# Storing the FFN part in bf16 without x, and adding x in the attention epilogue

## The diff under test

`part_sc` and the two tiles from which it is stored become bf16. The FFN stage no longer loads x and no longer adds it: VectorE copies the transposed tile. The epilogue of each chunk loads two slices, x (float32) and the FFN part (bf16), and GpSimd makes two adds. The bf16 slice lands in a half of `vTf`, the buffer of the transposed v; so its load waits for the v transposes of the pair (`npe_vtr`), and the next pair's writes to `vTf` wait for the last add. A load of `part_sc` in `emit_prep` is left out.

```diff
-    part_sc = nc.dram_tensor("part_sc", [T, C], F32).ap()
+    part_sc = nc.dram_tensor("part_sc", [T, C], BF).ap()
...
-            ptile = st_p0.enter_context(nc.sbuf_tensor("ptile", [128, C], F32))
-            ptileb = st_p0.enter_context(nc.sbuf_tensor("ptileb", [128, C], F32))
+            ptile = st_p0.enter_context(nc.sbuf_tensor("ptile", [128, C], BF))
+            ptileb = st_p0.enter_context(nc.sbuf_tensor("ptileb", [128, C], BF))
...
-                nldx = [0, 0, 0, 0]
-                r.wait("sync", "sAC", r.cnt["sAC"])
-                nldx[0] = r.emit("sync", lambda e, t0=t0: e.dma_start(
-                    xtile[0][:, :], x_in[t0:t0 + 128, :]))
                 for tt in range(QT // 128):
                     par = tt % 2
-                    if tt + 1 < QT // 128:
-                        r.wait("sync", "sDV", prev_add[(tt + 1) % 2])
-                        nldx[tt + 1] = r.emit("sync", lambda e, t0=t0, tt=tt, p=(tt + 1) % 2:
-                                              e.dma_start(xtile[p][:, :],
-                                                          x_in[t0 + (tt + 1) * 128:
-                                                               t0 + (tt + 2) * 128, :]))
...
-                    r.wait("vector", "sSY", nldx[tt])
                     r.wait("vector", "sGP", prev_dma[par])
-                    ndv_tt = r.emit("vector", lambda e, p=par, wpt=wpt: e.tensor_tensor(
-                        ptile2[p][:, :], wpt[:, :], xtile[p][:, :], ALU.add))
+                    ndv_tt = r.emit("vector", lambda e, p=par, wpt=wpt:
+                                    e.tensor_copy(ptile2[p][:, :], wpt[:, :]))
...
+            fslice = [vTf[:, 0:1024], vTf[:, 1024:2048]]
...
-                h = 2 * p + hip
-                r.wait("sync", "sGC", state["ngp_add"][par])
-                state["nsy_part"][par] = r.emit(
-                    "sync", lambda e, h=h, sq=sq, par=par: e.dma_start(
-                        xtile[par].ap().rearrange("p (i d) -> p i d", i=16),
-                        part_sc.rearrange("(s i pp) c -> s pp i c", i=16, pp=128)
-                        [sq][:, :, h * 64:(h + 1) * 64]))
...
                 nld = r.emit("sync", lambda e, h=h, sq=sq, par=par: e.dma_start(
                     xtile[par].ap().rearrange("p (i d) -> p i d", i=16),
+                    x_in.rearrange("(s i pp) c -> s pp i c", i=16, pp=128)
+                    [sq][:, :, h * 64:(h + 1) * 64]))
+                r.wait("sync", "sPE", state["npe_vtr"])
+                nld2 = r.emit("sync", lambda e, h=h, sq=sq, par=par: e.dma_start(
+                    fslice[par].rearrange("p (i d) -> p i d", i=16),
                     part_sc.rearrange("(s i pp) c -> s pp i c", i=16, pp=128)
                     [sq][:, :, h * 64:(h + 1) * 64]))
                 r.wait("gpsimdc", "sAC", nac_ep)
-                r.wait("gpsimdc", "sSY", nld)
+                r.wait("gpsimdc", "sSY", nld2)
+                r.emit("gpsimdc", lambda e, par=par, stg=stg: e.tensor_tensor(
+                    stg[:, :], stg[:, :], xtile[par][:, :], ALU.add))
                 state["ngp_add"][par] = r.emit(
                     "gpsimdc", lambda e, par=par, stg=stg: e.tensor_tensor(
-                        stg[:, :], stg[:, :], xtile[par][:, :], ALU.add))
+                        stg[:, :], stg[:, :], fslice[par], ALU.add))
...
                 r.wait("tensor", "sAC", state["nac_ep"])
+                r.wait("scalar", "sGC", max(state["ngp_add"]))
+                r.wait("sync", "sGC", max(state["ngp_add"]))
...
+                state["npe_vtr"] = r.cnt["sPE"]
```

More of the change, by code:

```diff
@@ L696, in build_program @@
                      "pcons": [0, 0], "nac_qk": 0, "nsy_part": [0, 0], "ngp_add": [0, 0],
-                     "nst_a2": [0, 0], "pA_free_ac": [0, 0], "pending_w1": None}
+                     "nst_a2": [0, 0], "pA_free_ac": [0, 0], "pending_w1": None, "npe_vtr": 0}
             def emit_prep_bx(p, hip, sq):
```

## The program it belongs to

```python
x = L0_attn_X
xn = _layernorm(x, axis=-1)
x = x + _L0_attn_ref(xn, Wq, bq, Wk, bk, Wv, bv) + _L0_ffn_ref(xn, W_r, W_k, W_v, mu_r, mu_k)
...
# ffn: x_prev is xn one token earlier, zero for the first
xr = mu_r * x + (1.0 - mu_r) * x_prev
xk = mu_k * x + (1.0 - mu_k) * x_prev
r = jax.nn.sigmoid(jnp.einsum('btc,dc->btd', xr, W_r))
k_act = jnp.square(jax.nn.relu(jnp.einsum('btc,dc->btd', xk, W_k)))
out = r * jnp.einsum('btc,dc->btd', k_act, W_v)
```

```python
attn = jnp.exp(hi - max_vals[bidx, qblk][..., None])
low_attn = jnp.exp(low - row_max - 10000.0 * hi_mask) * BLK
num = hi_out * hi_corr[..., None] + low_out * low_corr[..., None]
den = hi_norm * hi_corr + low_norm * low_corr + 1e-06
return num / den[..., None]
```

## Where the time went without the edit

| | |
|---|---|
| time, two runs | 6039.53 and 6072.75 us, median 6056.14 us |
| the profiled execution, its own time | 6052.62 us |
| its span, slowest core | 6051.1 us (all cores 6003.5 to 6051.1 us) |
| TensorE matmul busy | 3169.1 us (52%) |
| VectorE busy | 2504.3 us (41%) |
| ScalarE busy | 1708.7 us (28%) |
| GpSimd busy | 213.4 us (4%) |
| DMA on the chain that ended last | 21% |
| DMA moved | 223.65 MB, mean 37 GB/s |

### Profiler output for the unedited kernel

The page is one execution under the profiler, slowest core; times in us unless marked ns, Lnnn a source line. Parts: engine busy times, 40 slices in busy tenths (PEclk is TensorE's granted clock), DMA queues, the critical chain, the costliest instruction groups (busy, mean ns, idle before and its releaser), DMA issues.

```text
span 6051.1 us, 57673 instructions; the slowest of 8 cores (6003.5 to 6051.1 us)
## 1 busy us (share of the span) xinstructions
PE 3169.1 (52%) x11513; PEld 1115.8 (18%) x11513; DVE 2504.3 (41%) x5263; ACT 1708.7 (28%) x2627; POOL 213.4 (4%) x269
## 2 busy tenths in 40 slices
PE   1121113333323335676676676676666667676676
PEld 0021101111111111222122122122122122122222
DVE  3421224334443332543553552652642643553454
ACT  2200000000000001453343344354344244254254
POOL 0000010000000000000000000000000000000000
PEclk9965556677667766787687788788788688687688
DMA  1233002221222221100100110110110110111010
GB/s 62 66 75 78 2 16 61 65 64 44 59 56 70 70 66 35 29 22 18 33 19 22 28 27 22 25 30 22 23 32 20 25 32 15 30 29 22 21 25 18
DMA packets 523435, 223.65 MB, mean 37 GB/s; under 512 B 494794, under 2 KB 495986, under 8 KB 522930
## 3 DMA queue, kind: packets, MB, share of 16 engines
q1 hardware_dynamic: 486994, 155.63, 10.7%
q0 software_dynamic: 36128, 64.34, 4.5%
HBM read 167.40 MB, written 47.73 MB: 36 GB/s over the span
## 4 chain that ended last, share of the span: by engine, by line
PE 36%; DMA 21%; DVE 16%; ACT 14%; issue 10%; DVEq 1%; ACTq 1%; POOL 0%; SPq 0%; POOLq 0%
PE pA L765 9%; PE pS L840 9%; ACT aT L855 7%; PE pO L808 7%; DVE bm L773 4%; PE pA L994 4%; DMA bx<-bsm_dram 3%; DMA fW<-wT_r 3%; PE pA L516 3%; DMA fW<-wT_v 2%; DMA fW<-wT_k 2%; ACT stage L933 2%; DMA nb<-norm_all 2%; DMA xtile<-x 2%; DVE fA L501 2%
## 5 line engine op out<-in xcount | busy, mean ns | idle before, releaser
L773 DVE TENSOR_REDUCE bm<-pA 128x16 f32<-128x512 f32 x2048 | 1416.4, 692 | 1311.8 <-PE pA L765 1153.5
L855 ACT ACTIVATE aT<-pS 128x1024 bf16<-128x1024 f32 x1024 | 1048.8, 1024 | 967.9 <-PE pS L840 927.2
L765 PE MATMUL pA<-ktp,qtp 64*128 64x512 bf16 x2048 | 883.2, 442 | 620.0 <-DMA bx<-bsm_dram 243.9
L808 PE MATMUL pO<-aT,vtm 128*65 128x512 bf16 x2048 | 720.2, 438 | 360.0 <-ACT aT L855 358.3
L840 PE MATMUL pS<-rhsc,lhsc 128*128 128x512 bf16 x2048 | 729.4, 446 | 29.0 <-DVE rhsc L729 29.0
L516 PE MATMUL pA<-fA,fW 128*128 128x512 bf16 x1536 | 417.6, 425 | 290.4 <-DMA fW<-wT_r 75.1
L765 PEld LDWEIGHTS pA<-ktp,qtp 64*128 64x128 bf16 x2048 | 190.2, 95 | 1322.7 <-issue 1318.9
L417 PE MATMUL pB<-bis_cnt,ones 128*128 128x32 f32 x116 | 35.1, 396 | 684.7 <-DVE bis_cnt L413 684.7
L808 PEld LDWEIGHTS pO<-aT,vtm 128*65 128x65 bf16 x2048 | 238.7, 125 | 706.4 <-issue 567.1
L516 PEld LDWEIGHTS pA<-fA,fW 128*128 128x128 bf16 x1536 | 151.8, 106 | 550.6 <-issue 450.8
L547 ACT ACTIVATE fR<-pA 128x512 bf16<-128x512 f32 x64 | 38.2, 597 | 720.0 <-PE pA L516 720.0
(11 more groups left out here) (144 smaller groups left out, 2362.4 us busy)
## 6 DMA issues: line engine op xcount, KB each, us to landing
xtile<-x SPq DMA_DIRECT2D x64, 512.0 KB
xtile<-part_sc SPq DMA_DIRECT2D x64, 512.0 KB
fW<-wT_r SPq DMA_DIRECT2D x64, 256.0 KB
fW<-wT_k SPq DMA_DIRECT2D x64, 256.0 KB
fW<-wT_v SPq DMA_DIRECT2D x64, 256.0 KB
bx<-bsm_dram POOLq DMA_DIRECT2D x32, 512.0 KB, 8.2
out<-stage SPq DMA_DIRECT2D x32, 512.0 KB
part_sc<-ptile POOLq DMA_DIRECT2D x16, 512.0 KB, 3.3
```

The lines of the kernel that those rows point to most:

```text
L765: e.matmul(pA[:, half * 512:(half + 1) * 512], qtp[p0:p0 + 64, ts0 + t * 128:ts0 + (t + 1) * 128], ktp[p0:p0 + 64, ts0 + kq * 512:ts0 + (k ...
L773: nred = r.emit("vector", lambda e, kq=kq, half=half: e.tensor_reduce(bm[:, kq * 16:(kq + 1) * 16], pA[:, half * 512:(half + 1) * 512] .re ...
L808: e.matmul(pO[:, sl * 512:(sl + 1) * 512], vtm[:, (sq * 16 + k) * 130 + hip * 65: (sq * 16 + k) * 130 + hip * 65 + 65], aT[bpar][:, sl * 5 ...
L855: e.activation(aT[bpar][:, :], pS[bpar][:, :], AF.Exp, scale=0.125))
```

## A guess before measuring

The prediction took the FFN block ends and head-pair ends to be bound by chains of transfers and adds, not bandwidth: 6056 - 24 (FFN) + 19 (attention), about 6050 us, range 6015 to 6080.

## Timing with the edit

The edit hardly moved the run time (-0.33%).

The changed kernel takes 6031.33 us (median of 39 runs) where the kernel before takes 6053.03 us (38 runs). The ratio is 0.9967, with a 95% interval of 0.9959 to 0.9974: about 20 us faster, clear of the noise and far inside 2%. The forecast was 6050 us from 6056, also a small gain (6 us); the measured gain is more than three times as large, and the time lies inside the range.

The account below looks back on a forecast made before the run.

Parts of the forecast that it names:

- the attention stage loses 19 us: End of each of eight head pairs: GpSimd's second add lengthens the chain before the output store by about 2.4 us.
- the load which the preparation no longer makes: Load dropped from the attention preparation: claimed to be off the chain, though 16 MB of small packets go with it.
- the price of a 256 KB store: End of an FFN block: a GpSimd store lands in 2.9 us, some 0.5 us between; four take about 13.7 us.
- the FFN term: Ends of the eight FFN blocks: 2.2 us from shorter stores plus perhaps 0.7 us ahead, 3 us each, 24 us.
- ahead of the first store 0.7 us is gained: FFN block end, before the first store: the sum no longer waits for x, perhaps 0.7 us a block.
- the faster copy on VectorE brings nothing: FFN block end: the faster VectorE copy is hidden behind the stores and brings nothing by itself.
- The strongest way to the other side: FFN stores save nothing; in attention, 128-byte pieces delay bx loads (9.6 against 8.2 us) per pair, plus adds: about 6086 us.

## Review

### Why the prediction was right in its sign and too small in its gain

**The main cause.** The change gained 38.8 us in the FFN stage and lost 19.4 us in the attention stage. The gain is at the end of each of the eight FFN blocks, where TensorE, VectorE and ScalarE do nothing but the transposes and the sums or copies of four tiles until four stores have landed. In the fourth block, on core 5, the time from the last result of the third matrix to the restart of VectorE fell from 18.6 to 13.4 us. As a mean over all blocks and cores it fell from 18.5 to 13.9 us, of which 3.8 us lie behind the first store and 0.8 us in front of it; that is 36 of the 38.8 us (the first block's stretch in front of its first store lies outside the measured stage), and where the other 3 us went was not traced. The loss is a second add on GpSimd ahead of the last output store of each of the eight head pairs, for which the next pair's projection waits.

**Forecast: the attention stage loses 19 us, by a second add of 2.4 us in the chain between pairs. Right.** The second add takes 2.12 us (one operand is bf16; the add with float32 operands takes 2.34 us). It lengthened the chain by 2.26 us a pair, and the next projection's wait for the output store by 2.4 us. The stage as a whole gives 19.4 us as a mean of eight cores, but from 12 to 27 us by the group of cores, so the agreement to the microsecond is partly luck. With the add of x left out and both loads kept, the attention stage fell by 18.3 us, to within 1.1 us of the kernel before, so the loads aren't what costs, give or take the same few us. That the load which the preparation no longer makes was off the chain is right too, as far as can be measured: the kernel before without it alone took 6052.7 us against 6051.1 us.

**Forecast: the FFN stage saves 3 us a block, 24 us in all. The mechanism was right, one term was mis-sized.** The forecast had the end of a block fall by 2.2 us from the first store on (15.9 to 13.7 us) and by 0.7 us ahead of it. The step that failed is the price of a 256 KB store. It was taken from another transfer of the same size, `rhsc<-qtp`, which lands in 2.9 us; four at some 3.4 us from one to the next gave 13.7 us. The stores themselves, 128 rows of 2 KB to DRAM, land in 2.3 us at the median. The view of `part_sc` in the changed kernel (the stores, and their landings):

```profile
L623 POOL DMA_DIRECT2D part_sc<-ptile x16: 540/540/581, 997.3 to 2156.2; - x16
L623 POOL DMA_DIRECT2D part_sc<-ptileb x16: 540/540/552, 1002.3 to 2159.1; - x16
...
DMA to landing us min/median/max: 2.3/2.3/4.5
```

In the last block on core 5 the second, third and fourth store follow each other at 2.85 us, the second follows the first at 3.48 us, and the four take 11.6 us to the restart of VectorE instead of the forecast 13.7 us. Over all blocks and cores the fall was from 15.55 to 11.71 us, 3.8 us a block where 2.2 us was forecast. That is 13 of the 15 us by which the FFN term fell short (38.8 against 24 us). Why a transfer of the same bytes between 64 partitions of SBUF takes 0.6 us longer was not tried. The kernel's own 512 KB stores were at hand and not a good price either: they landed in 3.2 us at the median and 5.8 us at most, with x being loaded beside them. With x gone and the stores left in float32, the median is 2.9 us and the longest 4.0 us. So x accounts for the 0.3 us at the median; part of the long landings stays without it. The first store of a block is the slow one: in the changed kernel the second store followed the first by 3.5 to 4.6 us in five of the eight blocks (means of eight cores) and by 2.8 us in the other three, and no run shows why.

The Trainium skill, in "DMA: Bandwidth & Descriptors", section "Anatomy of one DMA — SWDGE (gpsimd) path", prices a transfer from GpSimd at about 2.0 us plus its bytes at 436 GB/s; an estimate by it is 2.6 us for 256 KB and 3.2 us for 512 KB. The step of 0.6 us between the two sizes is what is measured here (2.3 and 2.9 us); the fixed part is 0.3 us lower in this kernel.

**What the forecast left unsaid: the two halves of the change need each other.** It priced them together, as four short stores with no x beside them, and so got the chain right; it did not say what either half is worth alone. Taking out the x loads and their sum alone saved 15.4 us of the FFN stage (6032.8 against 6051.1 us in all), bf16 alone 9.2 us (6037.2 us), the two together 38.8 us, 14 us more than their sum. The timed runs agree: the two alone gained 18.4 and 13.9 us, 32 us together, and the kernel with both, but without the add of x in the epilogue, gained 48 us (6002.9 us, four runs). There are two chains side by side, each of four transfers one after another: the x loads on SyncE's queue, some 4 us apart, and the stores on GpSimd's. With x in place, a shorter store only makes the sums, which wait for x, the limit: stores 4.0 us apart that land in 2.7 us at the median. With x gone, the stores alone set the pace, and only then is a half-size store worth its 0.6 us, four times a block.

**Forecast: ahead of the first store 0.7 us is gained, because the sum waited for x; the faster copy on VectorE brings nothing. The number was right by luck.** From the last result to the first store took 2.98 us before and 2.22 us after (means of all blocks and cores), 0.76 us less. With x gone and the copy still float32 it took 2.75 us. So the wait for x was worth 0.2 us, and 0.5 us came from the faster copy, which was put at nothing: 4 us over eight blocks. Behind the first store the copies are hidden, as forecast. The copy to bf16 takes 0.69 us; the float32 sum before and a float32 copy both take 1.22 us. The rows are those of the changed kernel and of the one with a float32 copy:

```profile
L619 DVE COPY ptile<-pT x16: 691/692/693, 996.0 to 2153.0; 128x1024 bf16<-128x1024 bf16 x16
```

```profile
L619 DVE CAST ptile<-pT x16: 1223/1225/1226, 994.8 to 2171.2; 128x1024 f32<-128x1024 bf16 x16
```

The Trainium skill, in "VectorE: DVE Perf Modes", section "The perf-mode tier table", gives a copy out of PSUM at most the 2x mode, and a tensor_tensor with a PSUM operand only 1x. The trace agrees: 1.22 us for the sum even where its output is bf16, 0.69 us for the bf16 copy. The sum's other input was float32 in every run, so the runs don't tell which operand sets its pace.

**The strongest way to the other side did not come.** It had the stores bound by a fixed cost, and the late 128-byte pieces of the part colliding with the loads of `bx`. The stores do shorten with their size, and `bx` lands in 8.3 us at the median on the slowest core, against 8.2 us before. Its longest landing was 9.6 us before and 10.6 us after on the slowest cores; over the eight cores the longest ranges from 9.2 to 9.9 us before and from 9.1 to 10.6 us after. With the add of x left out and those pieces still loaded, the attention stage was back within 1.1 us of its old length, so this costs nothing that can be seen beside the few us by which that stage moves.

### What to carry to other kernels

Where a barrier waits for a row of small transfers that follow one another, count the transfers and their landing times (here half the bytes still left 2.3 of 2.9 us), and take the landing time from the same kind of transfer with nothing else in flight. Where two such rows run side by side (a load that feeds a sum, and the store of the sum), shortening one of them only hands the limit to the other; remove one, then shorten the other. Work moved out of such a tail should not be put into another: half of this change's gain in the FFN stage went into an add of 2.1 us in front of the store that ends each pair.

### What the runs showed of the hardware

- A store of 128 rows from SBUF to DRAM on GpSimd's queue landed in 2.3 us at 256 KB and in 2.9 us at 512 KB at the median, with no other transfer of the kernel beside it on its core; the longest were 4.5 and 4.0 us. Beside the x loads the 512 KB store had a median of 3.2 us and a longest of 5.8 us. A 256 KB copy within SBUF, `rhsc<-qtp`, landed in 2.9 us, as long as the store of twice its size.
- GpSimd's add of 128x1024 took 2.34 us with two float32 operands and 2.12 us with one of them in bf16: halving one operand's bytes saved 9%.
